# Two attention layers on eight cores: values kept in SBUF, one value projection moved into other stages in 16 pieces, and feed weights in a freed key slot

## The chip, the cores and the metric

The program runs on the 8 cores of one Trainium2 chip. Cores 0 to 3 (one die) work on the first of two sequences, cores 4 to 7 on the second. Each core owns 256 of the 1024 rows of its sequence and works alone: nothing is exchanged between the cores. The metric is the device time of the slowest core, in microseconds (us).

## The reference, cut to what matters

Two layers follow each other. All matrices are 512 wide (16 heads of 32), the hidden layers 2048.

```python
# layer 0: cross attention of x (1024 rows) to ctx (2048 rows), then a feed-forward
q = x @ Wq + bq;  k = ctx @ Wk + bk;  v = ctx @ Wv + bv
x = x + softmax(q k^T / sqrt(32)) v @ Wo + bo
x = x + gelu(x @ W1 + b1) @ W2 + b2
# layer 1: masked self attention, norm, cross attention to ctx, norm, feed-forward, norm
x = layernorm(x + mha(x, x, mask, sa_*), g1, be1)
x = layernorm(x + mha(x, ctx, None, ca_*), g2, be2)
x = layernorm(x + relu(x @ w1 + b1) @ w2 + b2, g3, be3)
```

The second cross attention needs keys `ctx @ ca_kw + ca_kb` and values `ctx @ ca_vw + ca_vb` of the same 2048 context rows as the first. Neither depends on layer 0, so both can be computed at any time before that attention.

## The kernel before, in words

Products are in fp32r with every operand split into a high and a low part, so that each product of 128 x 512 is three matmuls per 128 rows of the contraction: high x high, high x low, low x high. The high part is an ACT copy, the low part a subtraction: on POOL for weights, on DVE for activations. A block of 128 output rows by 512 columns thus takes 4 x 3 = 12 matmuls.

The program is a chain of stages, each a block of its own with its own tiles and semaphores. All five engines meet at a barrier between two stages. On the path that is measured (the mask asks for no rows beyond the first 384, so the general branch is not taken) the stages are, with their place in the profiled span:

- `ctx0` (12 to 210 us), function `project`: the context comes in four chunks of 512 rows. For each chunk four matrices are applied in order: Wk ("T", turned: the result has features on partitions), Wv ("V": the result has rows on partitions), ca_kw (T), ca_vw (V). A fifth product makes the queries of 384 rows. T results are split and stored to HBM in two parts; V results are evicted into `v_out` (L486) and stored to HBM as `v` (L353). Work on the mask goes on beside it.
- `attn0` (222 to 455): cross attention for 384 rows. Eight units of two heads. For each unit SP loads queries, keys (three copies of parts stacked on partitions) and values (`v_sb`, L689). TensorE computes scores twice: a first pass (L756) for the row maxima, which DVE reduces, and a turned second pass (L787) whose tiles ACT exponentiates (L901). POOL adds pairs of tiles (L738), TensorE weighs the values and sums the pairs (L798, L802).
- `ff0` (457 to 533): feed-forward of the 384 rows; 16 weight pieces of 512 KB go through four stage slots.
- `self_384` (540 to 581), `project` again: queries (T, multiplied by `live` on POOL, L503), keys (T) and values (V) of the masked attention from three row tiles. `attn1_384` (592 to 662): four units of four heads over 384 keys, three key blocks each. `close_384` (to 671): the norm. `query2_384` (to 681): the queries of the second cross attention, from weights that `attn1_384` has split ahead (L930).
- `attn2` (693 to 848): second cross attention, 256 rows, four units of four heads. `ff1` (858 to 926): its norm, the last feed-forward and the last norm.

Within a stage the order on each engine is written out in the code: an engine runs its list from the top, and an instruction that waits holds everything behind it on that engine. This is also so on SP, which issues all DMAs from one list and waits on semaphores before some. In `attention` a plan (`FILL`) says which first-pass tile, value product and sum follow each second-pass step.

The weights of a feed-forward pass through four slots (`FeedWeights`). Those that exist before the stage ("early") are filled at the end of the attention ahead; `ff0` has four early slots, `ff1` has two early ones and makes two more, `w_stage`, when it starts (L1072 loads both kinds).

## Time and profile before

| | |
|---|---|
| time, median of 3 runs | 927.84 us (927.23 to 928.52) |
| the profiled execution, its own time | 927.67 us |
| its span on core 3, the slowest (spans 907.0 to 925.9) | 925.9 us |
| TensorE / ACT / POOL / DVE busy | 84% / 40% / 40% / 45% |
| read from HBM, written to HBM | 83.39 MB, 31.72 MB |

TensorE is busy most of the span, but not evenly: the two long attentions, `ctx0` and `ff0` keep it over 90% busy, while from 533 to 693 us it is idle for long stretches and its clock is often at the lower of its two levels. In the rows below a matmul's own duration is the time it takes in the pipeline; the pitch, from the start of one to the start of the next, is what a row of them costs.

### The profile page before, as it was taken

Reading aid. Unit: us, or ns where it says so; the run is one execution under the profiler, and the core shown is the slowest. Engines: PE = TensorE matmul, PEld = TensorE weight load, DVE = VectorE, ACT = ScalarE, POOL = GpSimd, SP = SyncE. Lnnn points to the kernel's source line nnn. Section 1 sums busy time; section 2 is a strip of 40 time slices with the busy share of each in tenths; the row PEclk is TensorE's granted clock in tenths of the full one; section 3 lists DMA queues with packets and bytes.
Section 4 is the critical chain, followed back from the end, with each engine's and each line's share of the span. In section 5 each row is a group of like instructions: output and inputs, shape, how many; then the busy total and the mean of one; then the engine's idle time right before and its main releaser. Section 6 shows DMA issues by size and latency. Waiting matters only on the chain. (4 is left out here: it accounts for less than half of the span.)

```text
span 925.9 us, 11804 instructions; the slowest of 8 cores (907.0 to 925.9 us)
## 1 busy us (share of the span) xinstructions
PE 781.3 (84%) x4543; PEld 526.6 (57%) x4543; DVE 420.7 (45%) x640; ACT 365.7 (40%) x684; POOL 372.6 (40%) x206
## 2 busy tenths in 40 slices
PE   4999999993899999999799947367648999996695
PEld 2878888881444444443488846144333666653585
DVE  2233333233766868670432112235518667602554
ACT  2321212220366566667454222043210566663461
POOL 2600000206355656567233226252236567773331
PEclk9999999995599999999889969658865799998698
DMA  7796754448713444430252053552059936202930
GB/s 176 228 269 214 232 184 140 137 148 219 160 30 77 103 105 104 104 114 1 32 163 91 1 148 118 140 141 61 24 127 262 240 86 139 92 1 24 237 115 23
DMA packets 84015, 115.96 MB, mean 125 GB/s; under 512 B 17648, under 2 KB 52976, under 8 KB 80880
## 3 DMA queue, kind: packets, MB, share of 16 engines
q1 hardware_dynamic: 83952, 115.14, 46.9%
q8 instruction: 38, 0.62, 0.3%
q14 instruction: 25, 0.20, 0.1%
HBM read 83.39 MB, written 31.72 MB: 124 GB/s over the span
## 5 line engine op out<-in xcount | busy, mean ns | idle before, releaser
L901 ACT ACTIVATE attn_prob<-attn_ps_t 128x384 f32<-128x384 f32 (+1 forms) x408 | 194.5, 528 | 136.8 <-PE attn_ps_t L787 113.6
L738 POOL TENSOR_TENSOR attn_pair<-attn_prob 128x768 f32<-128x768 f32 (+1 forms) x98 | 198.2, 2023 | 121.1 <-ACT attn_prob L901 120.8
L964 DVE TENSOR_REDUCE attn_mx<-sums 128x1 f32<-128x1024 f32 x160 | 192.0, 1220 | 103.3 <-PE sums L756 103.0
L756 PE MATMUL sums<-attn_k_st,attn_q_st 96*128 96x512 f32 (+1 forms) x352 | 137.2, 492 | 51.4 <-DMA attn_k_st<-k_hi 46.5
L787 PE MATMUL attn_ps_t<-attn_q_st,attn_k_st 99*128 99x256 f32 (+1 forms) x560 | 150.0, 362 | 14.5 <-ACT attn_q_st L906 7.8
L787 PEld LDWEIGHTS attn_ps_t<-attn_q_st,attn_k_st 99*128 99x128 f32 x560 | 94.4, 199 | 103.4 <-ACT attn_prob L901 77.3
L756 PEld LDWEIGHTS sums<-attn_k_st,attn_q_st 96*128 96x128 f32 x352 | 70.0, 230 | 96.8 <-issue 56.0
L496 POOL TENSOR_TENSOR ctx_w_lo<-ctx_w_stage,ctx_w_hi 128x512 fp32r<-128x512 f32 x20 | 26.1, 1330 | 145.0 <-ACT ctx_w_hi L416 134.2
L448 ACT ACTIVATE ctx_t_hi<-ctx_ps_y,ctx_b_col 128x512 fp32r<-128x512 f32 (+1 forms) x36 | 24.2, 677 | 118.1 <-PE ctx_ps_y L404 80.7
L724 POOL MEMSET attn_k_st<- 3x4096 f32 (+2 forms) x9 | 35.4, 3932 | 85.7 <-POOLq L56 85.3
L404 PE MATMUL ctx_ps_y<-ctx_xT_hi,ctx_w_hi 128*128 128x512 f32 (+1 forms) x144 | 58.1, 404 | 13.1 <-POOL ctx_w_lo L496 13.0
L476 DVE SCALAR_TENSOR_TENSOR ctx_t_lo<-ctx_ps_y,ctx_b_col,ctx_t_hi 128x512 fp32r<-128x512 f32 (+1 forms) x36 | 26.3, 735 | 87.9 <-ACT ctx_t_hi L448 87.9
L1354 POOL TENSOR_TENSOR ff_w_lo<-feed,ff_w_hi 128x1024 fp32r<-128x1024 f32 x12 | 30.3, 2528 | 76.3 <-ACT ff_w_hi L1297 76.3
L404 PE MATMUL ctx_ps_y<-ctx_xT_lo,ctx_w_hi 128*128 128x512 f32 (+1 forms) x144 | 57.3, 398 | 0.0
L404 PE MATMUL ctx_ps_y<-ctx_xT_hi,ctx_w_lo 128*128 128x512 f32 (+1 forms) x144 | 57.1, 396 | 0.0
L1336 DVE TENSOR_TENSOR ff_h_lo<-ff_h,ff_h_hi 128x384 fp32r<-128x384 f32 (+1 forms) x32 | 25.3, 792 | 68.9 <-ACT ff_h L1312 68.9
L802 PE MATMUL attn_ps_o<-attn_prob,attn_v_sb 128*32 128x384 f32 x512 | 56.3, 503 | 0.0
L404 PE MATMUL ctx_ps_y<-ctx_w_hi,ctx_xT_hi 128*128 128x512 f32 x128 | 51.1, 399 | 0.8 <-DVE ctx_t_lo L476 0.8
L404 PE MATMUL ctx_ps_y<-ctx_w_hi,ctx_xT_lo 128*128 128x512 f32 x128 | 50.7, 396 | 0.0
L404 PE MATMUL ctx_ps_y<-ctx_w_lo,ctx_xT_hi 128*128 128x512 f32 x128 | 50.7, 396 | 0.0
L1268 PE MATMUL ff_ps_h<-ff_xT_hi,ff_w_hi 128*128 128x384 f32 (+1 forms) x128 | 42.0, 328 | 2.1 <-DVE ff_xT_lo L1331 2.1
L906 ACT ACTIVATE attn_q_st<-sums 3x768 fp32r<-3x768 f32 (+1 forms) x16 | 14.5, 906 | 72.0 <-PE sums L764 71.5
(179 smaller groups left out, 1225.1 us busy)
## 6 DMA issues: line engine op xcount, KB each, us to landing
attn_k_st<-k_hi SPq DMA_DIRECT2D x64, 256.0 KB, 10.0
k_hi<-ctx_t_hi SPq DMA_DIRECT2D x32, 256.0 KB, 4.8
k_lo<-ctx_t_lo SPq DMA_DIRECT2D x32, 256.0 KB, 5.8
v<-ctx_v_out SPq DMA_DIRECT2D x8, 1024.0 KB, 6.0
attn_k_st<-k_lo SPq DMA_DIRECT2D x32, 256.0 KB, 9.5
feed<-in_L_xattn_W SPq DMA_DIRECT2D x16, 512.0 KB, 4.4
attn_v_sb<-v SPq DMA_DIRECT2D x8, 512.0 KB, 6.0
attn_v_sb<-v SPq DMA_DIRECT2D x4, 1024.0 KB, 11.0
```

The lines of the kernel that those rows point to most:

```text
L404: mm = nc.tensor.matmul(to, stationary, moving, start=(k == 0 and i == 0), stop=(k == KT - 1 and i == 2))
L476: nc.vector.scalar_tensor_tensor(out=t_lo[:, g, 0:W], in0=ps_y[:, g, 0:W], scalar=b_col[:, m, g:g + 1], in1=t_hi[:, g, 0:W].bitcast(F32), ...
L496: nc.gpsimd.tensor_tensor(w_lo[:, k], w_stage[:, i % 2, k], w_hi[:, k].bitcast(F32), ALU.subtract).then_inc(w_done, 1)
L724: nc.gpsimd.memset(k_st[3 * HD:ROWS, slot].bitcast(F32), -1.0).then_inc(minus_ones, 1)
L738: nc.gpsimd.tensor_tensor(pair[:, (u * ADDED + p) % PAIR_SLOTS, :], prob[:, slot_of(u, 2 * p), :], prob[:, slot_of(u, 2 * p + 1), :], ALU. ...
L756: mm = nc.tensor.matmul(ps_s[:, at, j, 0:width], q_st[0:3 * HD, slot, block * P:(block + 1) * P], k_st[0:3 * HD, slot, g, keys:keys + widt ...
L787: mm = nc.tensor.matmul(to, k_st[0:ROWS, slot, g, k * P:(k + 1) * P], q_st[0:ROWS, slot, g * queries:(g + 1) * queries], start=True, stop= ...
L802: mm = nc.tensor.matmul(out[(2 * i + g) * HD:(2 * i + g + 1) * HD, 0:queries], lefts[g], right[:, g * queries:(g + 1) * queries], start=fi ...
L901: nc.scalar.activation(prob[:, slot_of(u, k), j * BANK:(j + 1) * BANK], ps_t[:, j, 0:BANK], ACT.Exp, scale=SCALE).then_inc(exp_done, 1)
L964: nc.vector.reduce_max(mx[:, u % 2, n:n + 1], tile, AX.X).then_inc(s_done, 1)
L1268: mm = nc.tensor.matmul(ps_h[:, t % 2, 0:W], stationary, moving, start=(k == 0 and j == 0), stop=(k == KT - 1 and j == 2))
L1354: nc.gpsimd.tensor_tensor(lo, feed.place(2 * i + 1), hi.bitcast(F32), ALU.subtract).then_inc(w2_done, 1)
```

## The change

**Values in SBUF.** `values`, a tile of 128 x 16 x 512, stays in SBUF. V products are evicted straight into it (for `self_384` into `v1_384`), and `weigh_values` reads its columns there. The stores of `v`, the loads into `v_sb` and the waits on them are gone.

**The second value projection.** The matrix ca_vw leaves `ctx0`, which has three products for each chunk then. Its 2048 rows are made in 16 pieces of 128 rows (12 matmuls each) by a new class `Pieces`. The table of pieces: two after the transposes of `self_384` and two at its end; in `attn1_384` two at the start, two between first-pass tiles and six within the four units; one in `close_384`, one in `query2_384`. The pieces need their own operands, 14 items of 512 KB, which pass through two stage slots: SP loads item i once the low part of item i-2 is made, ACT makes the high part, POOL the low part. Two items are the value weights (w0, w1), eight are context columns (x0 to x7), and the other four replace the two 1 MB loads of `attn1_384` (query weights of the second attention, wq, and its own output weights, wo). Four items are made ready in `ff0`.

**Order in `self_384`.** ACT turns all four slices of x before it splits the first weights, and POOL multiplies the queries by `live` before it makes the low part of the third matrix, not after.

**Feed weights.** The four slots lie in the key slot of the third last unit of the attention ahead and are filled when that unit is done. `ff1` finds four early slots, not two.

**Smaller ones.** In `attn1_384` outputs and sums share one PSUM bank, and one ACT copy takes both out, where ACT and DVE took one each. `pair` has 2 slots there and 3 in `attn2`, instead of 4. Five row tiles that only the general branch needs are loaded there.

```diff
+class Pieces:
...
+    WIDE = 256
+    AFTER = {1: ["x2"], 3: ["x3"], 5: ["x4"], 6: ["wq0"], 7: ["x5"], 8: ["wq1"], 9: ["x6"], 10: ["wo0"], 11: ["x7"], 12: ["wo1"]}
+    ITEMS = ["w0", "w1", "x0", "x1"] + [item for items in AFTER.values() for item in items]
+    BEFORE = 4
...
+    def load(self, sp, i):
+        kind, number = self.ITEMS[i][:-1], int(self.ITEMS[i][-1])
+        source = self.context if kind == "x" else self.sources[kind]
+        wait_from(sp, self.lo_done, i - 1)
...
+        sp.dma_start(self.stage[:, i % 2], source[:, number * self.WIDE:(number + 1) * self.WIDE].rearrange(
+            "(k p) n -> p k n", p=P)).then_inc(self.stage_loaded[i % 2], 16)
...
+    def split(self, act, i):
+        act.wait_ge(self.stage_loaded[i % 2], 16 * (i // 2 + 1))
+        if self.ITEMS[i][0] == "x":
+            wait_from(act, self.ready, 2 * int(self.ITEMS[i][-1]) - 2)
+        self.nc.scalar.activation(self.split_to(i)[0], self.stage[:, i % 2], ACT.Copy).then_inc(self.hi_done, 1)
...
+    def low(self, pool, i):
+        hi, lo = self.split_to(i)
+        pool.wait_ge(self.hi_done, i + 1)
+        self.nc.gpsimd.tensor_tensor(lo, self.stage[:, i % 2], hi.bitcast(F32), ALU.subtract).then_inc(self.lo_done, 1)
...
+    def sync(self, sp, count):
...
+        for n in range(self.at["sp"], self.at["sp"] + count):
+            for i in self.items_after(n):
+                if i + 2 < len(self.ITEMS):
+                    self.load(sp, i + 2)
...
+    def tensor(self, pe, count):
...
+            if r == 0:
+                pe.wait_ge(self.lo_done, self.ITEMS.index(f"x{c}") + 1)
...
+            for k in range(KT):
+                x_hi, x_lo = self.xT_hi[:, c % 2, k, rows], self.xT_lo[:, c % 2, k, rows]
+                for i, (stationary, moving) in enumerate(((x_hi, w_hi[:, k, :]), (x_hi, w_lo[:, k, :]), (x_lo, w_hi[:, k, :]))):
+                    mm = self.nc.tensor.matmul(self.bank(n), stationary, moving, start=(k == 0 and i == 0), stop=(k == KT - 1 and i == 2))
+            mm.then_inc(self.ready, 1)
...
+    def vector(self, dve, count):
...
+            self.nc.vector.tensor_tensor(self.values[:, n, :], self.bank(n), self.b_row[:], ALU.add).then_inc(self.evicted, 1)
...
# project()
-        v_out = core.sbuf("v_out", [P, len(v_mats), HEADS, RW, HD]) if v_mats else None
...
+            if side:
+                side.tensor(pe, fill["turned"])
             for n, (c, m) in enumerate(work):
...
+            if side:
+                side.tensor(pe, fill["end"])
...
             for k in range(KT):
                 keep_turned(0, k)
-                if staged:
+                if staged and turned:
+                    split_first(k)
+            if staged and not turned:
+                for k in range(KT):
                     split_first(k)
...
+            ahead = 2 if wiped_products == [0] else len(staged)
+            for i in range(ahead):
+                weights_low(i)
             for n in wiped_products:
...
+            for i in range(ahead, len(staged)):
+                weights_low(i)
+            if side:
+                side.gpsimd(pool, fill["turned"] + fill["end"])
...
# attention()
+        if feed:
+            feed.place_slots(nc.sbuf_top + 4 * G * S * (SLOTS - 1 - (UNITS - 3) % SLOTS), tag)
...
-        v_sb = core.sbuf("v_sb", [P, V_SLOTS, G, KB, HD])
...
             for u in range(1, SLOTS):
                 load(u)
...
+            if side:
+                side.sync(sp, sum(fill["tiles"]))
+            for u in range(UNITS):
+                if side:
+                    side.sync(sp, sum(fill["steps"][u * KB:(u + 1) * KB]))
                 if u + SLOTS < UNITS:
+                    sp.wait_ge(v_done, (u + 1) * PAIRS)
                     load(u + SLOTS)
...
             if feed:
+                sp.wait_ge(v_done, (UNITS - 2) * PAIRS)
                 for n in range(len(feed.slots)):
                     feed.load(sp, n)
...
+                if side:
+                    act.wait_ge(d_done, u + 1)
+                    wait_from(act, o_divided, u - 1)
+                    nc.scalar.activation(od_raw[:, slot], ps_od[:], ACT.Copy).then_inc(o_out, 1)
...
+            if side:
+                side.scalar(act, fill["start"] + sum(fill["tiles"]))
+                maxima(uses.index(("turn", 0)) % 2, 0)
...
                     exps(u, k)
+                    if side:
+                        side.scalar(act, fill["steps"][u * KB + k])
+                        if k == 1 and u > 0:
+                            values_out(u - 1)
...
# close_and_feed()
-        early = len(feed.slots)
-        if early < STAGES:
-            feed.add_slots(core.sbuf("w_stage", [P, STAGES - early, feed.size]))
+        early = STAGES
...
                 feed.load(sp, n)
+                if side and (n - early) % 2 == 0 and (n - early) // 2 < Pieces.BEFORE:
+                    side.load(sp, (n - early) // 2)
...
# build_program()
+        values = stack.enter_context(nc.sbuf_tensor("values", [P, SC // P, D], F32, side="right"))
+        side = Pieces(nc, context, t["ca_vw"], t["ca_vb"], t["ca_qw"], values)
...
-            Matrix("T", p["Wk"], p["bk"], SC, k0), Matrix("V", p["Wv"], p["bv"], SC, (v0,)),
-            Matrix("T", t["ca_kw"], t["ca_kb"], SC, k2), Matrix("V", t["ca_vw"], t["ca_vb"], SC, (v2,)),
+            Matrix("T", p["Wk"], p["bk"], SC, k0), Matrix("V", p["Wv"], p["bv"], SC, values),
+            Matrix("T", t["ca_kw"], t["ca_kb"], SC, k2),
             Matrix("T", p["Wq"], p["bq"], FIRST, q0_first, first=CHUNKS)], mask, turned=True,
...
+                    Matrix("V", t["sa_vw"], t["sa_vb"], S, v1)], side=side, fill={"turned": 2, "end": 2})
...
+                              own, masked=True, ahead=(t["ca_qw"], *wq) if side else None, probs=4, pairs=2 if side else 3, side=side,
+                              fill={"start": 2, "tiles": [1, 0, 1, 0], "steps": [1, 0, 1, 1, 0, 1, 0, 1, 0, 0, 1, 0], "end": 0})
+                    close_attention(nc, const, f"close{tag}", own, OWN_TILES, (t["g1"], t["be1"]), side=side, fill=(1, 0))
...
+                    Matrix("T", None if side else t["ca_qw"], t["ca_qb"], OWN, q2, split=wq)], side=side, fill={"turned": 1, "end": 0})
...
+            attention(nc, const, "attn2", k2, q2, values, OWN, t["ca_ow"], t["ca_ob"], own, probs=4, pairs=3, feed=const["feed"])
```

SP's list at the start of `attn1_384`. `k_st` and `q_st` are a unit's keys and queries, `piece_stage` the stage slots of the pieces. First as it was, from the end of unit 0's loads:

```order
L685 DMA attn_384_k_st<-k_hi 32x384
L689 DMA attn_384_v_sb<-v 128x4x96
L694 DMA attn_384_prob<-in_L_xattn_sa_ob 128x512
L696 DMA attn_384_pair<-in_L_xattn_sa_ow 128x4x512
L696 DMA attn_384_pair<-in_L_xattn_ca_qw 128x4x512
L680 DMA attn_384_q_st<-q_hi 32x4x256 x2
```

As it is now at the same place:

```order
L855 DMA attn_384_k_st<-k_hi 32x384
L858 DMA attn_384_prob<-in_L_xattn_sa_ob 128x512
L273 DMA piece_stage<-in_ctx 128x4x256
L850 DMA attn_384_q_st<-q_hi 32x4x256 x2
L850 DMA attn_384_q_st<-q_lo 32x4x256
```

And as it is now behind the loads of units 1 and 2 (three for queries and twelve for keys each), where unit 3's followed before:

```order
L855 DMA attn_384_k_st<-k_hi 32x384
L273 DMA piece_stage<-in_L_xattn_ca_qw 128x4x256
L273 DMA piece_stage<-in_ctx 128x4x256
L273 DMA piece_stage<-in_L_xattn_sa_ow 128x4x256
L273 DMA piece_stage<-in_ctx 128x4x256
L850 DMA attn_384_q_st<-q_hi 32x4x256 x2
```

The two loads of 1 MB are gone. One item (x5) stands ahead of the loads of units 1 and 2; the four behind them (wq1, x6, wo0, x7) come after all thirty of those, and ahead of unit 3's.

ACT's list in the same stage, first before, then now. `wqhi` is the high part of the query weights, `q_st` the maxima turned into the queries' tile, `prob` an exponential.

```order
L930 ACTIVATE attn_384_wo_hi<-attn_384_pair 128x2048
L906 ACTIVATE attn_384_q_st<-sums_384 3x1024
L930 ACTIVATE wqhi<-attn_384_pair 128x2048
L901 ACT_TABLE_LOAD
L901 ACTIVATE attn_384_prob<-attn_384_ps_t 128x512
```

```order
L286 ACTIVATE piece_xT_hi<-piece_stage 128x1024
L286 ACTIVATE wqhi<-piece_stage 128x4x256
L286 ACTIVATE piece_xT_hi<-piece_stage 128x1024
L1102 ACTIVATE attn_384_q_st<-sums_384 3x1024
L1097 ACT_TABLE_LOAD
L1097 ACTIVATE attn_384_prob<-attn_384_ps_three 128x512
L1097 ACTIVATE attn_384_prob<-attn_384_ps_three 128x512
L286 ACTIVATE wqhi<-piece_stage 128x4x256
```

Two copies of 2048 columns have become halves of 1024, one of which (wq1) now stands behind the first step's two exponentials and ahead of all the others.

SP's list at the start of `ff1`, before and now:

```order
L1099 DMA ff_close_norm_g_row<-in_L_xattn_g 128x512
L1100 DMA ff_close_norm_s_row<-in_L_xattn_be 128x512
L1234 DMA ff_b_col<-in_L_xattn_b 128x16x1
L1072 DMA ff_w_stage<-in_L_xattn_w 128x4x256
L1072 DMA ff_w_stage<-in_L_xattn_w 128x2x512
L1237 DMA ff_b_row<-in_L_xattn_b 128x512
```

```order
L1321 DMA ff_close_norm_g_row<-in_L_xattn_g 128x512
L1322 DMA ff_close_norm_s_row<-in_L_xattn_be 128x512
L1483 DMA ff_b_col<-in_L_xattn_b 128x16x1
L1486 DMA ff_b_row<-in_L_xattn_b 128x512
L1321 DMA ff_norm_g_row<-in_L_xattn_g 128x512
L1322 DMA ff_norm_s_row<-in_L_xattn_be 128x512
```

The two weight pieces behind the first three rows have moved into the attention ahead.

## Rows read from the trace of the kernel before

**Rows 1.** The page: busy time and share of the span, by engine.
```profile
PE 781.3 (84%) x4543; PEld 526.6 (57%) x4543; DVE 420.7 (45%) x640; ACT 365.7 (40%) x684; POOL 372.6 (40%) x206
```

**Rows 2.** Windows by stage: us, busy PE, PEld, DVE, ACT, POOL; clock, DMA, GB/s.
```profile
11.90:208.50 196.60, 194.64 (x835) 155.14 (x835) 66.56 (x110) 45.70 (x76) 24.80 (x19) 1.00 0.66 196
...
457.00:533.00 76.00, 73.40 (x348) 64.76 (x348) 23.86 (x31) 34.45 (x53) 24.43 (x9) 0.93 0.32 87
540.00:581.00 41.00, 31.47 (x144) 26.30 (x144) 7.92 (x15) 12.08 (x24) 20.54 (x20) 0.79 0.49 149
...
592.30:662.50 70.20, 51.54 (x344) 32.40 (x344) 31.80 (x132) 24.59 (x37) 26.38 (x16) 0.72 0.39 93
662.50:671.40 8.90, 0.03 (x1) 0.06 (x1) 5.81 (x13) 1.58 (x2) 0.00 (x0) 0.71 0.21 59
671.40:681.00 9.60, 8.93 (x56) 8.19 (x56) 3.15 (x7) 3.09 (x8) 0.00 (x0) 0.74 0.19 54
...
858.60:926.00 67.40, 52.34 (x296) 45.18 (x296) 31.96 (x41) 28.52 (x51) 20.32 (x8) 0.85 0.44 126
```

**Rows 3.** Timeline of PE at 100 us and at 571 us: start, duration, instruction.
```profile
100.14 0.39 PE L404 MATMUL ctx_ps_y<-ctx_w_hi,ctx_xT_hi 128*128 128x512 f32 x1
100.37 0.39 PE L404 MATMUL ctx_ps_y<-ctx_w_lo,ctx_xT_hi 128*128 128x512 f32 x1
...
571.17 0.63 PE L404 MATMUL self_ps_y<-self_w_lo,self_xT_hi 128*128 128x512 f32 x1
571.60 0.63 PE L404 MATMUL self_ps_y<-self_w_hi,self_xT_lo 128*128 128x512 f32 x1
...
574.56 0.39 PE L404 MATMUL self_ps_y<-self_w_lo,self_xT_hi 128*128 128x512 f32 x1
```

**Rows 4.** The page: DMA issues, KB each, us to landing.
```profile
k_lo<-ctx_t_lo SPq DMA_DIRECT2D x32, 256.0 KB, 5.8
...
feed<-in_L_xattn_W SPq DMA_DIRECT2D x16, 512.0 KB, 4.4
```

**Rows 5.** Timeline of POOL, PE and SP in `self_384`.
```profile
554.98 10.02 POOL L496 TENSOR_TENSOR self_w_lo<-self_w_stage,self_w_hi 128x512 fp32r<-128x512 f32 x8 [4.38 <-ACT self_w_hi L416]
564.95 0.75 POOL L503 TENSOR_TENSOR self_t_hi<-self_t_hi,live 128x256 fp32r<-128x256 f32 x1
...
570.58 0.80 PE L404 MATMUL self_ps_y<-self_w_hi,self_xT_hi 128*128 128x512 f32 x1 [3.48 <-DVE self_t_lo L476]
...
581.54 0.37 SPq L353 DMA_DIRECT2D v<-self_v_out  x1
586.85 0.80 SPq L680 DMA_DIRECT2D attn_q_st<-q_hi  x2
```

**Rows 6.** Waits of PE from 540 to 693 us: total, times, longest.
```profile
PE sums L756 <- DMA attn_k_st<-k_hi: 20.4, 5, 11.5
```

**Rows 7.** Timeline of ACT and PE in `attn1_384`.
```profile
604.58 1.01 ACT L906 ACTIVATE attn_q_st<-sums 3x1024 fp32r<-3x1024 f32 x1
...
612.22 1.08 ACT L901 ACTIVATE attn_prob<-attn_ps_t 128x512 f32<-128x512 f32 x2
...
632.69 0.66 PE L756 MATMUL sums<-attn_k_st,attn_q_st 96*128 96x384 f32 x1 [4.67 <-DMA attn_k_st<-k_hi]
```

**Rows 8.** Timeline of DVE and POOL at 644.7 us.
```profile
644.53 0.16 DVE L976 TENSOR_TENSOR attn_parts<-attn_top,attn_parts 128x8 bf16<-128x8 f32 x1
644.73 2.37 DVE L978 TENSOR_TENSOR attn_parts<-attn_rest,attn_parts 128x8 bf16<-128x8 f32 x1
...
644.70 2.36 POOL L738 TENSOR_TENSOR attn_pair<-attn_prob 128x1024 f32<-128x1024 f32 x1
```

**Rows 9.** Timeline of DVE, ACT in `ff1`; then the wait of PE there.
```profile
856.25 1.41 DVE L1118 SCALAR_TENSOR_TENSOR rows<-rows,ff_close_norm_mv,ff_close_norm_g_row 128x512 f32<-128x512 f32 x2 [4.15 <-DMA ff_close_norm_s_row<-in_L_xattn_be]
...
869.49 1.06 ACT L1297 ACTIVATE ff_w_hi<-feed 128x1024 fp32r<-128x1024 f32 x1 [2.86 <-DMA feed<-in_L_xattn_w]
...
PE sums L1281 <- DVE ff_h_lo L1336: 3.9, 1, 3.9
```

More of the change, by code:

```diff
@@ L237, in ts_before @@
         return sum(is_t[:n])
-    def vs_before(n):
-        return sum(work[x][1] == work[n][1] for x in range(n))
     with ExitStack() as stack:
@@ L422, in keep_turned @@
             def keep_turned(c, k):
+                if k == 0 and c >= XS:
+                    act.wait_ge(y_ready, 4 * max(n for n in range(N) if work[n][0] == c - XS) + 4)
                 wait_for_source(act, c, k)
@@ L741, in _ @@
                         divide(u // TILE_UNITS - 1)
+                if side:
+                    side.gpsimd(pool, fill["steps"][u * KB + KB - 1])
+            if side:
+                side.gpsimd(pool, fill["end"])
             pool.wait_ge(o_done, KT - 1)
@@ L941, in _ @@
             values_out(LAST)
+            if side:
+                side.scalar(act, fill["end"])
             sums_out(LAST)
```

356 lines of the change are left out of this document (260 added, 96 removed).

## The prediction, made before the changed kernel was run

> **What bounds the kernel now.** I read the page's busy shares first: TensorE is busy 84% of the span, the others 45% or less [rows 1]. A share over the whole span hides the stages, so next the windows by stage [rows 2]. There the reader is to see two kinds of stage. In `ctx0` TensorE is busy 194.6 of 196.6 us at the full clock; in `ff0` 73.4 of 76. What is taken from TensorE in `ctx0` is therefore time gained, and what other engines do in `ff0` is hidden. In the self stages (540 to 681) it is different: TensorE is busy 31 of 41 us, 52 of 70, not at all in 9, and its granted clock averages 0.71 to 0.79. `ff1` has 52 of 67. Third, the waits: in the self stages the longest are for keys from HBM, 20.4 us in five waits [rows 6]; in `ff1` they are DVE's for the norm's row, ACT's for a weight piece, and TensorE's behind it [rows 9].
>
> **The price of a matmul.** One of 512 columns shows a duration of 0.39 us, but the next starts 0.23 us later. I take 0.2345: so the 816 of `ctx0` fill 191.4 of its 196.6 us [rows 2], and the rest is its slow start. At the lower level of the clock the pitch is 0.43 [rows 3]. A product of 12 matmuls is 2.8 us, or 5.1.
>
> **`ctx0`.** ca_vw had 4 chunks x 4 groups x 12 = 192 matmuls: 192 x 0.2345 = **-45.0 us**. The stage had no idle time to absorb this. New is that a T product now follows a T product at each chunk's seam: ACT may write a group of `t_hi` again only when the last product's store of it has landed. That takes 5.8 us [rows 4], a product 11.3 us, so I take 0. The bounds: below 0 nothing is to be had, since the stage is full; above, the stall of 3.5 us that the same wait made in `self_384` [rows 5], at four seams +14.
>
> **`ff0`.** Added are four ACT copies of 1.06 us (a copy of 1024 columns [rows 9]), four POOL subtractions of about 2.5 (two 128x512 ones of 1.25 [rows 5]) and 3 MB of loads. ACT works 34 of 76 us, POOL 24 [rows 2]. The items come three hidden tiles apart. 0, with a bound of +3, if a quarter of those 14 us lay on the path; less than 0 is excluded, as nothing is removed there.
>
> **`self_384`.** Pieces 0 and 1 need nothing of this stage. They start after the transposes, near 543.5, and cover the wait for the first weights' low parts, which was over near 550.7. After idling, TensorE ran the V product's first matmuls at the low clock and was at the full one by 574.56 [rows 3]; so I let 9 of the 24 be slow (3.9 us) and 15 fast (3.5): 7.4 us, to 550.9. The first product then runs at the full clock, where it ran at the low one before: it ends at 556.6 as it did. 0. Next POOL's order. It made eight low parts in 10.0 us and then eight multiplications of about 0.69 each; only after these could the query stores go and ACT use the slots again, so V began at 570.6 after a wait of 3.5 us [rows 5]. Now four low parts (560.0), the multiplications (565.5), then four low parts (570.6): V starts at about 568, follows POOL for one group, and ends at 576.9 instead of 580.6: -3.7. Then pieces 2 and 3 (+5.6), to 582.5. The item x3 goes into the slot that they read: ACT copies it after them (1.1), POOL subtracts (2.5), and the barrier waits for POOL: 586.1. Before, it waited for the V store, so the next stage began at 586.85; now at 587.3. **+0.5.**
>
> **`attn1_384`.** Queued behind each new wait is the rest of an engine's list, so I walk it. Pieces 4 and 5 start at 587.8 at the low clock and end after 7.4 us at 595.2; keys for the first tile would be there at 592.7, so the tile is 2.8 us later than before. Pieces 6 and 7 stand between the tiles. ACT takes the maxima at 605.6 (before 604.6, late because of the output weights [rows 7]), and the first exponential comes at 608 instead of 612.2: there ACT had waited for the query weights, which are smaller now. So far -4. SP, however, may load x5 only when x4's low part is made (595.2 + 1.1 + 2.5 = 598.8), and issues 30 DMAs after it, about 0.45 us each (two in 0.80 [rows 5]), to 612.8. Only then comes wq1, which takes 4.4 us to land [rows 4]. ACT waits for it in front of the second step's exponentials: 618.8, where they followed the first by 2 us. Pieces 8 and 9 go by beside this wait or just behind it; unit 1 starts some 2.7 us late. Piece 10 stands ahead of the value product whose end lets SP load unit 3's keys; their landing, for which TensorE waited until 632.7 [rows 7], comes at about 638.6, +5.9. From there TensorE was nearly full, so pieces 11 to 13 cost 3 x 2.8 = 8.4, less 2 for small waits and slow clock that they fill. Together +12.3. Last, DVE: an operation of 8 columns beside POOL's addition took 2.37 us, and the one before it 0.16 [rows 8]. The eight new subtractions make this more frequent; I count +1, between no hit that shows and 8 x 2.2 = 18. **+13.3;** its ends are -4 (all pieces in waits, the early start kept) and +33 (10 pieces at 2.8 and the block of 5).
>
> The Trainium skill (GPSIMD Engine Reference, 1. Specifications) says that GpSimd shares its SBUF interfaces with VectorE and that VectorE instructions with two SBUF inputs contend. This is a rule against the change, and the pair of rows agrees with it. Were each new POOL subtraction in this stage to catch such a DVE instruction, the result would be that of the third rival below.
>
> **`close_384`, `query2_384`.** The piece in the first lies in 8.9 us in which TensorE is idle [rows 2]; its eviction stands between two DVE steps, +0.7 (a DVE pass over 512 columns, half of the 1.41 of two [rows 9]). The one in the second stands ahead of the product: at most 5.1, but the product's first matmuls, slow before (mean clock 0.74 [rows 2]), then run at full speed: +3. **+3.7,** ends 0 and +6.
>
> **`attn0`, `attn2`.** No store or load of values; TensorE never waited for those. 0. With 3 pair slots POOL waits for a sum that TensorE issues at the step whose exponential POOL awaits anyway. 0, ends -1 and +3 (POOL is free a third of `attn2`).
>
> **`ff1`.** The norm's rows landed 6.5 us after their issue, behind them 1 MB of weights; DVE waited 4.15 us. Now three rows of 256 KB follow instead: I take -2.5 (ends 0 and -4, the whole wait). ACT waited 2.86 us for weight piece 4, ACT's order passed it on, and TensorE stood 3.9 us [rows 9] and then ran 1.5 us of matmuls at the low clock. With pieces 2 and 3 loaded in advance, SP's queue is free for piece 4: -5.4 (ends 0 and -6). **-8.**
>
> **The sum.** -45.0 + 0 + 0.5 + 13.3 + 3.7 + 0 - 8 = -35.5. The profiled execution took 927.67 us (span 925.9 and 1.8 around it), the median is 927.84: 892.2 and **892.3 us**. What comes late in place of the stalls: in `attn1_384` ACT and the keys of unit 3; in `ff1` TensorE itself.
>
> **Rivals.**
> 1. *The pieces are free.* For it: TensorE is idle 38 us in the four windows of the self stages [rows 2] and 11.5 between two of them [rows 6]. Against: three pieces stand in the full part of `attn1_384`, and a handshake of three engines is needed for each item. Then 927.8 - 45 - 8 = 875.
> 2. *T behind T stalls `ctx0`.* For: the 3.5 us at 570.6. Against: 5.8 us of landing in 11.3. Four seams: 892.3 + 14 = 906.3.
> 3. *POOL blocks DVE.* 892.3 - 1 + 18 = 909.3. For: 2.37 against 0.16. Against: DVE has slack, and eight hits of eight are many.
> 4. *The work was moved and not hidden.* All 16 pieces cost their length and only `ff1` gains: 920. For: the waits for keys remain, pieces come on top. Against: three of the seven places are waits now.
> 5. *Slower: the self stages stay at the low clock.* The pieces break up the work, tables and item waits leave gaps, and TensorE keeps to 1.2 GHz from 540 to 681: 192 x 0.43 = 82 us visible, 927.8 - 45 + 82 - 8 = 957. It decides from 53 us on. For: the clock means of 0.71 to 0.79. Against: the V product got back to the full clock within its first group [rows 3], and a piece is as long and as unbroken as that group.
> 6. *It doesn't do what it says:* the loads of context a second time (4 MB) take from the key loads what `ctx0` gains, no change. `ff0` and the self stages use half of the DMA time or less [rows 2].
>
> The Trainium skill (TensorE: Matmul & The Clock Gate, Part 1: The HAM clock gate) has the array throttled by default and activity lift it. By this rule alone pieces placed in waits would also speed up what follows, toward rival 1; the first product of `self_384` above is where I let it count.
>
> **Chances.** Forecast 0.58 (its own range 884 to 902, from the ends of `ff1` and half those of `attn1_384`), rival 1 0.12, rival 2 0.10, rival 3 0.06, rival 4 0.09, rival 5 0.03, rival 6 0.02. Range 875 to 911: from the first rival to just past the third. Differences under 0.2%, or 1.9 us, a measurement of this kernel can't tell from none. Faster 0.95, same 0.02, slower 0.03.
>
> **What will show it.** In the new profile: `ctx0` 151 to 153 us long, still above 98% busy; V in `self_384` starting near 568; the first exponential of `attn1_384` about 20.7 us after the stage's first DMA (before 25.4), then an idle ACT of 8 to 10 us that a DMA of the stage slot ends; `attn1_384` 12 to 14 us longer; no wait of TensorE in the first tiles of `ff1`. I am wrong if `ctx0` shows waits for stores, if ACT doesn't stand for wq1, or if the pieces run at a pitch of 0.43.

## The result and the profile after

The changed kernel takes **896.26 us** (median) against 927.54 of the kernel before: ratio 0.9661, 95% interval 0.9625 to 0.9698. That is 31.3 us less; 35.5 were forecast. The profiled execution took 896.63 us with a span of 894.8 on core 6. Faster was right and the size nearly; of the parts of which it is made two missed. The slowest core's span fell by 31.1 us (925.9 to 894.8), the mean of the eight cores' spans by 27.3 (917.3 to 890.0).

These are the busy shares on the page of the changed kernel, the answer to [rows 1]:

```profile
PE 768.6 (86%) x4543; PEld 520.2 (58%) x4543; DVE 435.8 (49%) x636; ACT 374.9 (42%) x692; POOL 392.5 (44%) x214
```

The work is the same (4543 matmuls), and TensorE was busy 781.3 us before. None of its work was removed; 12.7 us of busy time went, and its mean granted clock was 0.905 on the core of this page against 0.889 on the one before. The windows by stage answer to [rows 2] (us; busy PE, PEld, DVE, ACT, POOL; clock, DMA share, GB/s); the six are `ctx0`, `ff0`, `self_384` up to its barrier, `attn1_384` with `close_384`, `query2_384`, `ff1`:

```profile
12.20:158.50 146.30, 146.18 (x642) 118.33 (x643) 56.22 (x94) 42.95 (x71) 20.59 (x15) 1.00 0.82 182
409.60:498.20 88.60, 74.81 (x349) 65.73 (x349) 36.49 (x33) 38.24 (x57) 34.71 (x13) 0.89 0.39 114
498.20:540.00 41.80, 38.52 (x192) 32.19 (x192) 11.21 (x19) 14.21 (x26) 22.97 (x21) 0.94 0.49 158
551.40:643.20 91.80, 69.79 (x453) 49.27 (x452) 47.99 (x151) 31.22 (x45) 40.23 (x25) 0.87 0.29 78
643.20:666.90 23.70, 10.97 (x68) 9.62 (x68) 4.33 (x9) 3.44 (x8) 7.87 (x2) 0.72 0.42 112
831.10:894.80 63.70, 51.46 (x296) 44.52 (x296) 32.22 (x42) 28.53 (x51) 19.84 (x8) 0.88 0.42 117
```

The reader is to see two things. `ctx0` is still full, and 50 us shorter. In the self stages the granted clock rose, from 0.79 to 0.94 and from 0.72 to 0.87: with the pieces TensorE has work where it waited before. That the rise comes from them is shown below, by taking their matmuls out.

One core's trace hides how much the cores differ, so the comparison is made over all eight. "ctx0" goes from its first product to its last. Each other stretch goes from TensorE's first instruction in a stage to its first in the next: "self" from the first transpose of `self_384` to the first score tile of `attn1_384` (pieces 4 and 5 are in it), "attn1" from there to `query2_384`'s first transpose, "attn2" to `ff1`'s first transpose. Means of the eight cores, from one profiled execution of each kernel, in us:

| kernel | ctx0 | ff0 | self | attn1 | query2 | attn2 | ff1 |
|---|---|---|---|---|---|---|---|
| before | 194.8 | 82.9 | 52.3 | 76.9 | 21.8 | 163.9 | 65.5 |
| changed | 147.6 | 85.3 | 53.9 | 92.1 | 24.4 | 163.4 | 62.9 |
| changed, second time | 149.1 | 86.3 | 53.2 | 92.4 | 25.0 | 162.9 | 63.4 |
| before, no ca_vw in ctx0 | 146.7 | 82.9 | 51.6 | 76.7 | 21.7 | 163.8 | 65.2 |
| light pieces | 146.9 | 84.7 | 49.2 | 81.7 | 21.9 | 162.5 | 62.7 |
| light, short lows | 147.7 | 84.6 | 47.2 | 78.8 | 22.3 | 163.6 | 62.7 |
| light, short items | 147.4 | 83.7 | 47.6 | 79.0 | 22.4 | 170.0 | 62.9 |
| -1.0 rows first | 147.5 | 86.9 | 53.9 | 91.3 | 24.9 | 163.4 | 63.2 |
| and wq1 ahead | 147.8 | 85.7 | 53.7 | 87.3 | 25.3 | 162.6 | 63.3 |
| POOL's old order | 149.0 | 87.2 | 56.8 | 91.8 | 24.4 | 162.7 | 63.1 |
| ff0's items later | 147.9 | 84.1 | 54.4 | 92.8 | 25.4 | 162.8 | 63.8 |
| norm's rows ahead | 147.4 | 86.1 | 54.1 | 92.0 | 24.5 | 161.9 | 62.8 |
| joined | 148.5 | 86.6 | 55.3 | 88.9 | 25.0 | 161.5 | 62.8 |

`attn0`, 235 us in every kernel, and the 13 to 14 us between `ctx0` and it are left out. The kernels "no ca_vw", "light" and "short" leave work out and compute something else; they serve to price it. The 170.0 of the short items is from an execution in which one die ran 13 us longer in `attn2` at a lower clock; such runs are left out of all comparisons, and of this one only the stages up to there are used. Three profiles (changed the second time, POOL's old order, joined) come from one chip; in them the clock in `ctx0` was 0.98, in all others 1.00, and `ctx0` and `ff0` took 1 to 2 us more. Differences smaller than that carry nothing.

### The profile page after: what moved, and what is told of

It reads as the page before. It is cut to its first block and busy times, and to the rows that moved or that the text cites. A ratio compares the mean times of both kernels' runs of the same rounds, so it can differ in the third digit from the quotient of the medians.

```text
span 894.8 us, 11821 instructions; the slowest of 8 cores (883.6 to 894.8 us)
## 1 busy us (share of the span) xinstructions
PE 768.6 (86%) x4543; PEld 520.2 (58%) x4543; DVE 435.8 (49%) x636; ACT 374.9 (42%) x692; POOL 392.5 (44%) x214
## 5 line engine op out<-in xcount | busy, mean ns | idle before, releaser
L1097 ACT ACTIVATE attn_prob<-attn_ps_t 128x384 f32<-128x384 f32 (+1 forms) x384 | 181.1, 523 | 115.5 <-PE attn_ps_t L972 114.4
L972 PE MATMUL attn_ps_t<-attn_q_st,attn_k_st 99*128 99x384 f32 (+1 forms) x512 | 132.8, 355 | 8.9 <-ACT attn_prob L1097 6.1
L972 PEld LDWEIGHTS attn_ps_t<-attn_q_st,attn_k_st 99*128 99x128 f32 x512 | 82.3, 195 | 92.5 <-ACT attn_prob L1097 74.6
L1610 POOL TENSOR_TENSOR ff_w_lo<-feed_attn,ff_w_hi 128x1024 fp32r<-128x1024 f32 x16 | 40.8, 2555 | 65.5 <-ACT ff_w_hi L1551 65.5
L1592 DVE TENSOR_TENSOR ff_h_lo<-ff_h,ff_h_hi 128x384 fp32r<-128x384 f32 (+1 forms) x32 | 32.1, 1007 | 62.4 <-ACT ff_h L1566 62.3
L988 PE MATMUL attn_ps_o<-attn_prob,values 128*32 128x384 f32 x512 | 56.3, 503 | 0.0
L1102 ACT ACTIVATE attn_q_st<-sums 3x768 fp32r<-3x768 f32 (+1 forms) x16 | 14.5, 906 | 77.5 <-PE sums L949 76.7
L1522 PE MATMUL ff_ps_h<-ff_xT_lo,ff_w_hi 128*128 128x384 f32 (+1 forms) x128 | 41.4, 323 | 0.0
L1522 PE MATMUL ff_ps_h<-ff_xT_hi,ff_w_lo 128*128 128x384 f32 (+1 forms) x128 | 41.4, 323 | 0.0
L538 PEld LDWEIGHTS ctx_ps_y<-ctx_xT_hi,ctx_w_hi 128*128 128x128 f32 x144 | 27.6, 192 | 19.8 <-POOL ctx_w_lo L642 14.5
L1564 ACT ACTIVATE ff_h_hi<-ff_ps_h,ff_b_col 128x384 fp32r<-128x384 f32 (+1 forms) x32 | 16.8, 526 | 51.0 <-PE ff_ps_h L1522 50.9
## 6 DMA issues: line engine op xcount, KB each, us to landing
ctx_x<-in_ctx SPq DMA_DIRECT2D x3, 1024.0 KB, 11.4
```

The source lines that it names most:

```text
L538: mm = nc.tensor.matmul(to, stationary, moving, start=(k == 0 and i == 0), stop=(k == KT - 1 and i == 2))
L972: mm = nc.tensor.matmul(to, k_slot(slot)[0:ROWS, g, k * P:(k + 1) * P], q_st[0:ROWS, slot, g * queries:(g + 1) * queries], start=True, sto ...
L988: mm = nc.tensor.matmul(out[(2 * i + g) * HD:(2 * i + g + 1) * HD, 0:queries], lefts[g], right[:, g * queries:(g + 1) * queries], start=fi ...
L1097: nc.scalar.activation(prob[:, slot_of(u, k), j * BANK:(j + 1) * BANK], ps_t[:, j, 0:BANK], ACT.Exp, scale=SCALE).then_inc(exp_done, 1)
L1522: mm = nc.tensor.matmul(ps_h[:, t % 2, 0:W], stationary, moving, start=(k == 0 and j == 0), stop=(k == KT - 1 and j == 2))
L1592: nc.vector.tensor_tensor(h_lo[:, t % HR, :], h[:, t % 2, :], h_hi[:, t % HR, :].bitcast(F32), ALU.subtract).then_inc(h_done, 1)
```

## The experiments

### What ctx0 gave

```
- Matrix("T", ca_kw, ...), Matrix("V", ca_vw, ..., (v2,)),
+ Matrix("T", ca_kw, ...),          # attn2 reads v0
```

> The kernel before with one thing left out: ctx0 does not project the second cross attention's values, and that attention reads the first one's. It prices what the change takes out of ctx0, with nothing put back elsewhere. My theory (a full TensorE): ctx0 gets 45 to 48 us shorter, all other stages as before, so 927.5 - 46 = 881 to 883 us. Then the pieces with all they bring cost 896.3 - 882 = 14 to 15 us. Rival (T products that follow each other wait for stores): ctx0 gets only some 35 us shorter, 892 us, and most of what the changed kernel lost was lost in ctx0 and not in the self stages.

Measured: 875.37 us, in the one run that can be compared, where 881 to 883 were expected, beside 921.89 to 927.28 of the kernel before. `ctx0` fell from 194.8 to 146.7, 48.1 us, the other stages by 0.7 or less. So the stage gave all of the 45.0 of its 192 matmuls and 3 more. T behind T stalls nothing, and the second rival falls: a product of Wk took 11.0 us behind ca_kw where it had taken 11.2 behind ca_vw.

Where the other 3 us come from is seen when the stage is cut into products of 48 matmuls (means of the eight cores). The four of ca_vw had taken 11.75, 11.23, 11.23 and 11.34 us, 45.5 together. The first product of the stage, with the slow start in it, took 15.8 us before, 15.1 in this run and 15.9 in the changed kernel, so the slow start is not what went. The rest is up to 0.5 us on most of the other products; what makes these quicker was not tested.

Everything else that the change brings then costs 890.0 - 867.2 = 22.8 us in the mean of the eight cores' spans, where 14 to 15 were expected, and `ff1`'s gain of 2.6 is already in it.

### What the pieces themselves cost

```
- for k in range(KT): three matmuls        # 12 in a piece
+ one matmul, k = 0                        # 1 in a piece
```

> The changed kernel with 1 matmul of 12 in each of the 16 pieces (11 left out); loads, splits, subtractions, evictions and all waits stay. Theory 1 (the pieces' own TensorE time lies on the path where I put it: two at the end of self_384, three in the full part of attn1_384, part of the rest): 12 to 20 us faster than the changed kernel, 876 to 884 us, with self_384 5 us and the stretch from attn1_384 to query2_384 8 to 12 us shorter; ff0 unchanged. Theory 2 (the items set the pace: loads, POOL, ACT): less than 5 us faster, 891 to 896.

Measured: 879.11 us (877.09 to 880.91), ratio to the kernel before 0.9503 (0.9419 to 0.9586). Against the changed kernel self fell by 4.7 us, attn1 by 10.4, query2 by 2.6, together 17.7, as the first theory had it, and `ff0` by 0.6. The 176 matmuls left out are 41 us at the full clock's pitch. From `self_384`'s first transpose to `attn2`'s first score tile TensorE was busy 94.4 us in the light kernel and 127.4 in the changed one (means of the eight cores), so the pieces added only 33.0. The mean granted clock was 0.77 in self and 0.75 in attn1 without their matmuls, near the 0.75 and 0.72 of the kernel before, and 0.89 in both with them. An estimate from these: some 8 of the 41 us came back because all other matmuls ran at the higher clock, some 15 fell into time in which TensorE had been idle, and 17.7 are seen.

I had 5.6 visible at the end of `self_384`, 6.4 in the full part of `attn1_384` and 3 before the query product, 15 together: some 3 us too few. This count leaves out pieces 4, 5 and 10, which in the forecast delay SP's loads.

### POOL's subtractions or the loads

```
- tensor_tensor(lo, stage[:, i % 2], hi, subtract)          # 1024 columns
+ tensor_tensor(lo[:, 0:1], stage[:, i % 2, 0:1], ...)      # 256, for w0, w1 and the x items
```

> The same light pieces, and POOL subtracts a quarter of the columns for the items of context and of the value weights (three quarters left out); the query and output weights' items stay whole. Against the light pieces. Theory A (POOL's subtractions block DVE in ff0 and attn1_384): ff0 falls back by 2 to 5 us to the length it had before the change, attn1_384 by 1 to 4. Theory B (ff0 is longer because the items' loads delay the feed weights' loads): ff0 unchanged within 1 us, total within 2 us.

```
+ the loads and ACT's splits of the same items: 256 columns, 128 KB
```

> As the kernel with light pieces and short subtractions, and the same items are also loaded and split to a quarter only (128 KB in place of 512 KB, 256 columns in place of 1024). Theory B (loads): ff0 falls by 2 to 5 us to its length before the change. Theory A (POOL): ff0 as in the kernel with short subtractions, within 1 us. In attn1_384 I expect at most 2 us.

Measured: medians of 876.63 and 882.47 us (intervals of the ratios 0.9373 to 0.9559 and 0.9285 to 0.9689, so the totals tell nothing of the two; the stages do). Short subtractions left ff0 at 84.6, where it varied from 82.9 to 91.5 between cores. Short loads made it 83.5 to 84.1 on all eight: the spread went, though the mean fell by only 0.9 and not by the 2 to 5 of theory B. Theory A falls for `ff0`: POOL is not the cause. In attn1 it is one: 81.7 became 78.8, within the 1 to 4 us of theory A, and self fell by 2.0. Whether the short subtractions help there because they hold up DVE less, or because SP may load the next item sooner, these two runs don't separate.

What the loads do is seen in the changed kernel's `ff0`, on core 6. SP's queue and ACT's list, start, duration, instruction, idle time before it and what ended it:

```profile
411.88 0.37 SPq L1294 DMA_DIRECT2D feed_attn<-in_L_xattn_W  x1
412.29 0.54 SPq L272 DMA_DIRECT2D piece_b_row<-in_L_xattn_ca_vb  x1
412.88 0.43 SPq L273 DMA_DIRECT2D piece_stage<-in_L_xattn_ca_vw  x1
414.10 2.95 SPq L1294 DMA_DIRECT2D feed_attn<-in_L_xattn_W  x2
417.09 0.99 SPq L273 DMA_DIRECT2D piece_stage<-in_L_xattn_ca_vw  x1
...
424.94 1.06 ACT L1551 ACTIVATE ff_w_hi<-feed_attn 128x1024 fp32r<-128x1024 f32 x1 [2.80 <-DMA feed_attn<-in_L_xattn_W]
...
453.07 1.06 ACT L1551 ACTIVATE ff_w_hi<-feed_attn 128x1024 fp32r<-128x1024 f32 x1 [2.35 <-DMA feed_attn<-in_L_xattn_W]
```

Both value-weight items and their bias row, broadcast to 128 partitions, stand among the first feed weights. In this stage the two took 10.5 us to land (median), the feed weights 6.7 (4.4 before [rows 4]):

```profile
feed_attn<-in_L_xattn_W SPq DMA_DIRECT2D x12, 512.0 KB, 6.7
piece_stage<-in_ctx SPq DMA_DIRECT2D x4, 512.0 KB, 3.5
piece_stage<-in_L_xattn_ca_vw SPq DMA_DIRECT2D x2, 512.0 KB, 10.5
```

### ff0's items two weight pieces later

```
- if side and (n - early) % 2 == 0 and (n - early) // 2 < 4: side.load(sp, (n - early) // 2)
+ the same with (n - early) // 2 - 2; ACT's splits and POOL's subtractions moved with it
```

> The changed kernel, whole computation; in ff0 the four items are loaded, split and subtracted two weight pieces later, so that no item's load stands among the first feed weights' loads. Theory B (item loads in front of the first feed loads make ACT wait, 86 to 89 us on some cores and 84 on others): ff0 is 83 to 84.5 us on all cores, mean 1 to 2 us less than the changed kernel's 85.3. Theory C (any load of an item costs its share wherever it stands): 85 again.

Measured: 899.32 and 897.65 us (ratio 0.9555 to 0.9828), which settles nothing in the total. `ff0` took 84.0 to 84.4 us on every core, mean 84.1, where the six whole kernels with the items in their old place had means of 85.3 to 87.2 and cores up to 92. ACT's waits for feed weights, means of the eight cores: 0 before the change, 3.7 us in the changed kernel, 0.15 here. Theory B holds. One us remains over the 82.9 of before, and I did not trace it. The waits are not all of it on the two cores where `ff0` was longest, 1 and 6 with 87.9 and 88.6 us: ACT waited 4.8 and 5.1 us there, and TensorE was also busy 1.3 to 1.7 us longer, at a clock of 0.91 where core 3 had 0.93 before. Core 4, with 6.1 us of waits and 0.93, took 86.1.

### The start of attn1_384: the block of DVE

```
+ memset(k_slot(slot)[96:99], -1.0) for the three slots
  side.gpsimd(pool, fill["start"])
- memset(k_slot(slot)[96:99], -1.0) for the three slots
```

> The changed kernel, whole computation; in attn1_384 POOL sets the rows of -1.0 of the three key slots (4.25 us) at the start of the stage, when it is idle, and not behind the item x4. So its addition of the bias and its subtractions for wq0 and x5 come earlier, and DVE's splitting of the first maxima, three operations of 2.1 to 2.2 us each beside them (0.16 without), meets at most one of them. Theory 1 (the DVE block is real, but SP's loads set the pace behind it): the first exponential comes 3 to 5 us earlier, ACT then waits 5 to 7 us for wq1 instead of 2.1, and attn1_384 gets less than 1.5 us shorter. Theory 2 (the DVE block was on the path to the end): attn1_384 gets 3 to 5 us shorter.

In the changed kernel DVE, POOL and the wait of TensorE at this place, core 6:

```profile
559.87 2.11 DVE L1180 TENSOR_TENSOR attn_top<-attn_mx 128x8 f32<-128x8 f32 x1
561.90 0.16 DVE L1182 TENSOR_TENSOR attn_parts<-attn_mx 128x8 bf16<-128x8 f32 x1
562.10 2.19 DVE L1184 TENSOR_TENSOR attn_rest<-attn_top,attn_parts 128x8 f32<-128x8 f32 x1
564.21 0.16 DVE L1185 TENSOR_TENSOR attn_parts<-attn_top,attn_parts 128x8 bf16<-128x8 f32 x1
564.40 2.19 DVE L1187 TENSOR_TENSOR attn_parts<-attn_rest,attn_parts 128x8 bf16<-128x8 f32 x1
...
555.29 4.25 POOL L897 MEMSET attn_k_st<- 3x1536 f32 x3
559.62 2.34 POOL L900 TENSOR_TENSOR rows<-rows,attn_prob 128x1024 f32<-128x1024 f32 x1
561.92 2.34 POOL L291 TENSOR_TENSOR wqlo<-piece_stage,wqhi 128x1024 fp32r<-128x1024 f32 x1
564.22 2.34 POOL L291 TENSOR_TENSOR piece_xT_lo<-piece_stage,piece_xT_hi 128x1024 fp32r<-128x1024 f32 x1
...
566.74 1.01 PE L949 MATMUL sums<-identb,attn_parts 128*3 128x128 bf16 x8 [8.25 <-DVE attn_parts L1187]
```

Three of the five DVE operations on 8 columns end only when a POOL operation does; each of the two between starts in the last 0.06 us of a POOL operation and costs 0.16. The Trainium skill (GPSIMD Engine Reference, 1. Specifications) has GpSimd and VectorE share their SBUF interfaces. The trace agrees, with about 2.0 us a hit: a tiny operation ends with the POOL operation that it meets. TensorE stood 8.25 us, to 566.74, for the last first-pass maxima and this chain, which alone took 6.7. Measured: 903.73 us (902.51 and 904.96, ratio 0.9609 to 0.9887), again with nothing in the total; `ff0`, which this edit doesn't touch, happened to be at 86.9. With the rows set first, the first exponential came 21.0 to 24.9 us after the stage's first DMA, where the changed kernel has 27.3 to 28.4. And then ACT, core 5 (its stage's first DMA was at 546.05):

```profile
568.18 1.08 ACT L1097 ACTIVATE attn_prob<-attn_ps_three 128x512 f32<-128x512 f32 x2
577.56 1.06 ACT L286 ACTIVATE wqhi<-piece_stage 128x1024 fp32r<-128x1024 f32 x1 [8.30 <-DMA piece_stage<-in_L_xattn_ca_qw]
```

ACT's wait for wq1, 1.0 to 2.3 us in the changed kernel, grew to between 4.8 and 8.3, and attn1 got 0.9 us shorter. That is the first theory: SP's list sets the pace, and the block of DVE lay hidden in front of it.

### And wq1's load ahead of unit 2's

```
- load(1); load(2); side.sync(sp, sum(fill["tiles"]))
+ load(1); side.sync(sp, sum(fill["tiles"])); load(2)
```

> As the kernel with the -1.0 rows first, and SP issues wq1's and x6's loads between the loads of units 1 and 2, not behind both (some 7 us earlier). Theory 1: ACT's wait for wq1 goes, and attn1_384 gets 3 to 6 us shorter than in the changed kernel. Theory 2 (the DVE block alone): no more than the kernel with the rows first gains, within 1 us. Rival 3 (TensorE is full from unit 1 on, so that neither matters): both kernels within 1 us of the changed kernel in this stage.

SP and ACT on core 1:

```profile
562.89 0.60 SPq L855 DMA_DIRECT2D attn_k_st<-k_hi  x1
563.54 0.62 SPq L273 DMA_DIRECT2D piece_stage<-in_L_xattn_ca_qw  x1
566.29 0.39 SPq L273 DMA_DIRECT2D piece_stage<-in_ctx  x1
...
567.64 1.09 ACT L1098 ACTIVATE attn_prob<-attn_ps_three 128x512 f32<-128x512 f32 x2
568.61 1.06 ACT L286 ACTIVATE wqhi<-piece_stage 128x1024 fp32r<-128x1024 f32 x1
571.83 1.09 ACT L1098 ACTIVATE attn_prob<-attn_ps_three 128x512 f32<-128x512 f32 x2 [2.16 <-PE attn_ps_three L976]
```

wq1 is there when ACT comes to it, here and on four other cores; on the remaining three ACT waits 0.3, 0.8 and 2.6 us. attn1 fell to 87.3 us, 4.8 less than in the changed kernel, where the rows alone had given 0.9. What the earlier load gives with POOL's order left as it was has not been run. Median 898.09 (895.83 and 900.36, interval 0.9541 to 0.9834).

### POOL's order in self_384

```
- ahead = 2 if wiped_products == [0] else len(staged)
+ ahead = len(staged)
```

> The changed kernel, whole computation; in self_384 POOL makes all eight low parts ahead of its multiplications again, as the kernel before did. It isolates the reordering that my sum gave -3.7 us. Theory 1 (the reordering is worth its 3.7 us): self_384 (first transpose to attn1_384's first tile, 53.9 us in the mean of the cores) gets 3 to 4 us longer. Theory 2 (the reordered subtractions of V's weights make V wait again, and the gain is lost): less than 1.5 us longer.

Measured: 905.67 us (901.91 and 909.43, ratio 0.9684 to 0.9822). Self took 56.8 us; the changed kernel had 53.9 the first time and 53.2 on this chip, so +2.9 to +3.6. A store of the queries is waited for again, as in [rows 5]: ACT waits for it before it takes the next group out, DVE's low part follows ACT, and TensorE's V product follows DVE. Here on core 1:

```profile
517.35 0.58 ACT L591 ACTIVATE self_t_hi<-self_ps_y,self_b_col 128x384 fp32r<-128x384 f32 x1 [7.89 <-DMA q_lo<-self_t_lo]
...
518.64 0.50 PE L538 MATMUL self_ps_y<-self_w_hi,self_xT_hi 128*128 128x512 f32 x1 [3.00 <-DVE self_t_lo L623]
```

The reordering is worth about what the forecast gave it.

### The norm's rows of ff1 loaded in attn2

```
+ in attention, ahead of the feed weights: dma_start(norm_rows, g2), dma_start(norm_rows, be2)
- the two loads at the start of ff1
```

> The changed kernel, whole computation; the two rows of the norm that opens ff1 are loaded during attn2, into the free part of the feed weights' key slot, not at the start of ff1. Theory 1 (what makes DVE wait there is the rows' own landing of some 6 us and not the weights behind them, so the early slots gained nothing on it): DVE's wait of 3.5 us goes and the time from the start of ff1's block to TensorE's first transpose falls by 3 to 3.5 us. Theory 2 (ACT's square root and its table load are as late as the rows): less than 1 us.

DVE in the changed kernel (core 6), where the wait stands that [rows 9] shows of before:

```profile
828.84 1.41 DVE L1340 SCALAR_TENSOR_TENSOR rows<-rows,ff_close_norm_mv,ff_close_norm_g_row 128x512 f32<-128x512 f32 x2 [3.51 <-DMA ff_close_norm_s_row<-in_L_xattn_be]
```

and with the rows ahead (core 5):

```profile
829.38 2.34 POOL L1620 TENSOR_TENSOR ff_w_lo<-feed_attn,ff_w_hi 128x1024 fp32r<-128x1024 f32 x1 [11.96 <-ACT ff_w_hi L1561]
...
830.25 0.15 DVE L1346 BATCH_NORM_AGGREGATE ff_close_norm_mv<-ff_close_norm_stats 128x2 f32<-128x6 f32 x1
830.51 2.42 DVE L1350 SCALAR_TENSOR_TENSOR rows<-rows,ff_close_norm_mv,feed_rows_attn 128x512 f32<-128x512 f32 x2
```

The wait is gone. From attn2's last product to ff1's first transpose it takes 8.16 us on each core; the changed kernel has 8.6 to 12.0, mean 9.6, the kernel before 8.2 to 11.4, mean 9.7. So the original change gave nothing here. The rows ahead gain 1.4 in the mean and 2.4 on core 6, under the 3 to 3.5 expected, for two reasons. On most cores the rows had come earlier than on the one I read. And behind the wait stands the next one: DVE's first operation now starts while POOL subtracts, so the two take 2.42 us where they took 1.41, 1.0 of the 3.5 lost again. Median 898.87 (898.48 and 899.25, 0.9561 to 0.983).

### The three edits joined, and the changed kernel beside it

> The changed kernel once more, on the same chip as the two beside it, so that its stages' means over the cores are known from a second execution. Stages within 1 us of the first one's, except ff0, which varies between 84 and 89 us from core to core; total 894 to 899 us.

> Whole computation; the three edits that the stages answered to, joined: the -1.0 rows first and wq1's load between the loads of units 1 and 2 in attn1_384, ff0's items two weight pieces later, the norm's rows of ff1 loaded in attn2. Theory 1 (they lie in different stages and add up): attn1_384 87.3 us in the mean, ff0 84.1, the time from attn2's last product to ff1's first transpose 8.2 on every core; 4.8 + 1.5 + 1.4 = 7.7 us less in the mean and some 9 less on the slowest core: 886 to 890 us against the changed kernel's 896 to 898. Theory 2 (cores that run ahead wait elsewhere, or a later stage takes the gain back): under 3 us.

Measured: the changed kernel 900.38 us, ratio 0.9678 (0.9634 to 0.9722); joined 894.52, ratio 0.9627 (0.9584 to 0.9671); both medians are of six runs. The five runs of each that are compared: 896.93 to 902.59, mean 899.5, and 892.3 to 897.12, mean 894.2. The joined kernel is faster by 5 us, less than the 9 expected on the slowest core and more than the 3 of the second theory; in the mean of all cores' spans it is 891.0 against 886.9. By the stages attn1 gave 3.5 (4.8 expected), the norm's rows 1.2 and `ff1` itself 0.6, `self_384` lost 2.1, and `ff0` gave nothing although ACT waits for no feed weight in it on any core. There TensorE's clock was lower, down to 0.85 on one die:

```profile
409.20:496.80 87.60, 77.10 (x348) 68.11 (x348) 30.23 (x33) 38.22 (x57) 33.76 (x13) 0.85 0.43 116
```

It was busy 77.1 us where the same matmuls took 73.6 at 0.91 with the items later alone. In all three profiles of this chip TensorE is busy longer in `ff0` (74.6, 75.5 and 76.0 us in the mean) than in any of the others (73.1 to 74.3), so the chip has a part in it; whether joining the edits has one too stays open.

The loss in self is a load's. ACT waits there for the masked attention's key weights (1 MB), core 0 of the changed kernel on this chip, then of the joined one:

```profile
506.01 2.20 ACT L552 ACTIVATE self_w_hi<-self_w_stage 128x512 fp32r<-128x512 f32 x4 [3.81 <-DMA self_w_stage<-in_L_xattn_sa_kw]
...
507.74 2.19 ACT L552 ACTIVATE self_w_hi<-self_w_stage 128x512 fp32r<-128x512 f32 x4 [9.13 <-DMA self_w_stage<-in_L_xattn_sa_kw]
```

The load landed 7.0 to 8.7 us after its issue in the one (mean 8.0) and 8.4 to 11.6 in the other (mean 10.1). The three joined cores that take longest in self (56.7 to 58.0 us) are the three with 11.3 to 11.6, and their second product waits 2.5 to 4.7 us for low parts that stand behind this copy. With the items later alone it had landed after 9.5 in the mean, in the first execution of the changed kernel after 8.8. Why it lands later was not tested.

## Right and wrong, step by step

The slowest core before (3) against the slowest after (6), and the means of all eight, in us. The stretches are those of the table above. Since self ends at the first score tile, 2.3 of the 13.3 forecast for `attn1_384` (its pieces 4 and 5) stand with it here.

| stretch | forecast | slowest cores | mean |
|---|---|---|---|
| `ctx0` and the gap behind it | -45.0 | -48.3 | -46.2 |
| `attn0` | 0 | +0.6 | 0.0 |
| `ff0` | 0 | +5.5 | +2.4 |
| self | +2.8 | +1.0 | +1.5 |
| attn1 with `close_384` | +11.7 | +12.7 | +15.2 |
| query2 | +3 | +1.7 | +2.7 |
| `attn2` | 0 | -0.3 | -0.4 |
| `ff1` with the wait ahead of it | -8 | -4.3 | -2.7 |
| start of `ctx0` | 0 | +0.3 | +0.2 |
| sum | -35.5 | -31.1 | -27.3 |

**ctx0.** The term was sized by the pitch of its own matmuls, and these gave just that; the other products became a little quicker too, which I had at nothing. The forecast's check of the pitch had a flaw: of the 816 matmuls the last 48 have 384 columns and start 0.18 us apart (204.66, 204.84, 205.02 on core 3), so the stage held 8 us beside its pitch and not 5. T behind T: 0, as taken.

**self_384.** V started 25.2 us after the stage's first transpose, forecast 28, since the first two products ran fast behind the pieces. It waits no more for a store, and the order of POOL is worth 2.9 to 3.6 of its 3.7.

**attn1_384.** The size came out by a chain half of which was right. Right was SP's half. On core 6 wq1's load was issued 25.9 us after the stage's first DMA, forecast 25.5, and ACT copied it after 30.5 where the forecast had 31.5. Unit 3's keys were there after 52.7 us (45.8 before), forecast 51.3. They are waited for 3.75 us, still:

```profile
596.97 1.39 PE L941 MATMUL sums<-attn_k_st,attn_q_st 96*128 96x384 f32 x3 [3.75 <-DMA attn_k_st<-k_hi]
```

Wrong was the start: on core 6 the first exponential came at 27.3 and not at 20.7, since DVE stood behind POOL three times, some 6 us, where I had counted +1 in all. So the idle ACT of 8 to 10 us that a DMA of the stage slot ends did not show (2.13), and I had said that I am wrong if ACT doesn't stand for wq1. The experiment that puts POOL's row setting first shows that both hold at once: up to 8.3 us of it appear as soon as the block goes, and the stage is nearly as long. The third rival's mechanism was there, and was nearly free, because a later wait covered it. In the mean of the cores attn1 is 3.5 over its forecast. The walk was read from core 3, where the first exponential had come at 25.4 and the stretch had taken 79.1 us before; on the other cores it had come at 21.9 to 24.3, and the mean stretch was 76.9.

**ff0** is a step that failed: 0 was taken, with +3 as its end; it was +2.4 in the mean and +5.5 on the slowest core. I weighed the copies and subtractions against idle engines and left out that the items' loads stand in SP's queue and among the feed weights just where these are latest. DVE's small operations were not the cause.

**ff1** missed as well: -8 forecast, -3.7 in the stage and -0.7 ahead of it on the slowest core, -2.6 and -0.1 in the mean. The early slots did end the stall on nearly all cores: 62.6 to 63.7 us in the first execution (in the second two cores had 65.1 and 65.9), 62.6 to 69.5 before. But I had read its size, 5.4, from the one core that ended last, and three of the eight had none of it. The norm's rows gained nothing from shorter transfers behind them; they wait for their own landing.

Together, on the slowest cores: ctx0 3.3 better, ff0 5.5 and ff1 3.7 worse, the rest 1.5 better. So the total is near the forecast in part because misses of opposite sign met, and because the slowest core gained more than the mean.

None of the rivals came in as told. The first (875) is refuted by 17.7 us of visible pieces, the second by `ctx0` without a stall, the third by the 0.9 us that removing this block of DVE gave, the fourth by the same 17.7, where it needs 41 and more, and the fifth by the clock, which rose in the self stages. There 12 of the 16 pieces on core 6 ran at a pitch of 0.23 to 0.24, the other four at 0.28 to 0.42 in the mean. The sixth, no change, is refuted by the total. By the Trainium skill (TensorE: Matmul & The Clock Gate, Part 1: The HAM clock gate) activity lifts the throttle, and the self stages' 0.94 and 0.87 agree.

## What to carry to other kernels

Work moved from a full stage into one that waits still costs what of it can't be hidden there, 17.7 of 41 us here, and its loads have a place in a queue: put these where the stage's own loads are not yet, or no longer, the latest. Before the removal of a wait is priced, find the next one behind it (the block of DVE, then wq1's load; the norm's rows, then POOL's subtraction), and price both. Price a stall from all cores, not from the one that ended last.
